# The four last stages of a two-layer network written into one block, with premultiplied matrices and dummy products

### What does this kernel compute?

```python
x = x + gb0 * experts(h)                                  # first layer, 64 experts
h = layernorm(x) * (1 + ca) + sa                          # stage 1
xn = h * rsqrt(mean(h * h) + 1e-5) * norm_w
# stage 2, for each direction (forward: channels 0-63, backward: channels 64-127, time reversed)
z, xBC, dt = split(xn_half @ in_w.T)
x_, B, C = silu(conv4(xBC) + conv_b)                      # conv over 4 tokens
dt = softplus(dt + dt_bias)                               # 2 heads
y = state_space_scan(dt, A, B, C, x_) + D * x_
y = rmsnorm(y * silu(z)) * gnorm_w
out = concat(y_f @ outp_f.T, y_b @ outp_b.T) @ op_w.T + op_b
x = x + ga * (h + out)
h = layernorm(x) * (1 + cb) + sb                          # stage 3
prob = softmax(h @ w_router + b_router)                   # stage 4
mask = top4_of_16(prob)
y = (relu(h @ w1.T + b1) * repeat(mask, 32)) @ w2.T + b2
x = x + gb * y
```

### What was edited?

The four blocks are gone; their work is appended to each engine's program inside the experts' block (`window_tail`), in the experts' PSUM banks, and the waits between the stages are semaphores alone. The double norm takes its second mean square without the normalised rows: with u the centred input and r1 its inverse root, mean(h²) is r1²·mean(c1²u²) + 2·r1·mean(c1·s1·u) + mean(s1²), where the sums come from three small products on the squares and the input, and the constants from GpSimd. The mixer's output is multiplied ahead with the output matrix, the gate and the centring matrix (`GCI`, `OCG`, `ZW`), so that the products of `YN` add straight into the centred input of the next norm (`d3`); a second pair of products gives the uncentred one (`o_ps`). The router's logits are taken from `D3` before the reciprocal root is applied, with the layer's scale premultiplied into `wr` and `w1`. The mask of the blocks is added as a product of -3e38 into the hidden pre-activation before the relu, and the relu is shared by ScalarE and VectorE. Jobs of the mixer go in the order z, B, C, x. Seventeen dummy products stand in seven waits (`TAIL_FILL`); before, twenty stood in the waits of the two norms (`FILL`) and none in the mixer and the feed-forward part.

```diff
...
+TAIL_FILL = (3, 3, 3, 1, 3, 2, 2)
...
+def window_prepared(nc, g, m, f, sb, sem, small):
...
+    def gpsimd_last(pool):
+        mul = ALU.mult
+        gate, centre, shape = z.G1.broadcast_to([P, P]), z.C2, [WT, WTILES, WT]
+        nc.gpsimd.tensor_tensor(z.GCI[:, 0, :], g.center[:, :], gate, mul)
+        nc.gpsimd.tensor_tensor(z.GCI[:, 1, :], g.ident[:, :], gate, mul).then_inc(z.s_pre, 1)
+        pool.wait_ge(m.s_load, 16 * m.loads)
+        nc.gpsimd.tensor_tensor(z.kept[:, :, :], g.ident[0:WT, 0:WT].unsqueeze(1).broadcast_to(shape),
+                                m.exists[0:WT, :].unsqueeze(2).broadcast_to(shape), mul).then_inc(z.s_kept, 1)
+        nc.gpsimd.tensor_tensor(z.gob[:, :], z.G1, g.vec["op_b"], mul)
+        nc.gpsimd.tensor_tensor(z.gb2[:, :], z.G2, g.vec["b2"], mul).then_inc(z.s_kept, 1)
+        pool.wait_ge(f.s_load, 16 * f.loads)
+        nc.gpsimd.tensor_tensor(z.wr[:, :], f.wr[:, :], centre.broadcast_to([P, BLOCKS16]), mul)
+        nc.gpsimd.tensor_tensor(z.w1[:, :], f.w1[:, :], centre.broadcast_to([P, HID1]), mul).then_inc(z.s_w1, 1)
...
+    def tensor(pe):
+        pe.wait_ge(z.s_columns, 2)
+        nc.tensor.matmul(z.fixed_ps[:, 0:1], g.center[:, :], z.crossed[:, :], start=True, stop=True)
+        nc.tensor.matmul(z.fixed_ps[:, 1:2], g.ones[:, :], z.meansq[:, :], start=True, stop=True).then_inc(z.s_fixed, 1)
...
+def window_tail(nc, g, w, m, f, z, banks, sb, sem, out):
...
+    JOBS = (3, 1, 2, 0)
...
+    def tensor(pe):
+        idle = gates[:, 1, :]
+
+        def scale_mixer_weights(dr):
+            rows = slice(HD * dr, HD * (dr + 1))
+            return nc.tensor.matmul(z_ps[dr], m.wp[rows, :], OCG[rows, :, :].rearrange("k a b -> k (a b)"),
+                                    start=True, stop=True)
+
+        pe.wait_ge(s_x, 1)
+        nc.tensor.matmul(d2, g.center[:, :], w.X[:, :], start=True, stop=True).then_inc(s_d, 1)
+        for t in range(WTILES):
+            nc.tensor.matmul(ms2[:, t, 2:3], w.X[:, t * WT:(t + 1) * WT], z.fixed[:, 0:1], start=True, stop=True)
+        fill(nc, g, idle, TAIL_FILL[3])
+        pe.wait_ge(s_sq, 1)
+        for t in range(WTILES):
+            mm = nc.tensor.matmul(ms2[:, t, 0:2], SQ2[:, t * WT:(t + 1) * WT], z.squares[:, :], start=True, stop=True)
+        mm.then_inc(s_ms, 1)
+        pe.wait_ge(z.s_pre, 1)
+        nc.tensor.matmul(ocg_ps, m.op[:, :], z.GCI[:, :, :].rearrange("o a b -> o (a b)"), start=True, stop=True).then_inc(s_ocg, 1)
+        pe.wait_ge(s_inv, 1)
+        for t in range(WTILES):
+            mm = nc.tensor.matmul(r1[:, t * WT:(t + 1) * WT], R1[:, t:t + 1].broadcast_to([WT, P]), g.ident[0:WT, 0:WT],
+                                  start=True, stop=True)
+        mm.then_inc(s_r, 1)
+        pe.wait_ge(s_ocgev, 1)
+        for dr in range(DIRS):
+            mm = scale_mixer_weights(dr)
+        mm.then_inc(s_z, 1)
+        fill(nc, g, idle, TAIL_FILL[0])
+        pe.wait_ge(z.s_kept, 1)
+        pe.wait_ge(s_inv, 2)
+        for t in range(WTILES):
+            mm = nc.tensor.matmul(r2[:, t * WT:(t + 1) * WT], R2[:, t:t + 1].broadcast_to([WT, P]), z.kept[:, t, :],
+                                  start=True, stop=True)
+        mm.then_inc(s_r, 1)
+        fill(nc, g, idle, TAIL_FILL[1])
...
+        pe.wait_ge(s_xb, 2)
+        nc.tensor.matmul(d3, g.center[:, :], XB[:, :], start=True, stop=False, skip_group_check=True)
...
+        fill(nc, g, idle, TAIL_FILL[4])
+        pe.wait_ge(s_wt, 1)
+        for dr in range(DIRS):
+            for t in range(TS):
+                for h in range(2):
+                    mm = nc.tensor.matmul(w_ps[dr][HD * h:HD * (h + 1), t * P:(t + 1) * P],
+                                          WT2[:, dr, t, h:h + 1].broadcast_to([P, HD]), g.ident[:, :], start=True, stop=True)
+            mm.then_inc(s_wb, 1)
+        for dr in range(DIRS):
+            pe.wait_ge(s_yn, dr + 1)
+            mm = nc.tensor.matmul(d3, ZW[:, dr, 0, :], YN[:, dr, :], start=False, stop=(dr == DIRS - 1), skip_group_check=True)
+        mm.then_inc(s_d3, 1)
+        fill(nc, g, ups[:, 0, :], TAIL_FILL[2])
+        pe.wait_ge(s_sq3, 1)
+        for t in range(TS):
+            mm = nc.tensor.matmul(ms3[:, t:t + 1], SQ3[:, t * P:(t + 1) * P], g.mean_col[:, :], start=True, stop=True)
+        mm.then_inc(s_ms3, 1)
+        pe.wait_ge(z.s_w1, 1)
+        pe.wait_ge(s_d3c, 1)
+        for t in range(TS):
+            mm = nc.tensor.matmul(lg[:, t, :], D3[:, t * P:(t + 1) * P], z.wr[:, :], start=True, stop=True)
+        mm.then_inc(s_lg, 1)
+        fill(nc, g, ups[:, 0, :], TAIL_FILL[5])
+        pe.wait_ge(s_r3, 1)
+        for t in range(TS):
+            mm = nc.tensor.matmul(r3[:, t * P:(t + 1) * P], R3[:, t:t + 1].broadcast_to([P, P]), g.ident[:, :],
+                                  start=True, stop=True)
+        mm.then_inc(s_rs3, 1)
+        for dr in range(DIRS):
+            mm = nc.tensor.matmul(o_ps, ZW[:, dr, 1, :], YN[:, dr, :], start=(dr == 0), stop=(dr == DIRS - 1))
+        mm.then_inc(s_o, 1)
+        fill(nc, g, ups[:, 0, :], TAIL_FILL[6])
+        pe.wait_ge(s_xn3, 1)
+        for c in range(CH):
+            nc.tensor.matmul(h_ps[c], z.w1[:, c * P:(c + 1) * P], XN3[:, :], start=True, stop=False, skip_group_check=True)
+        pe.wait_ge(s_mk, 1)
+        for t in range(TS):
+            mm = nc.tensor.transpose(mt_ps[:, t, :], MK[:, t, :], f.identb[:, :])
+        mm.then_inc(s_mt, 1)
+        pe.wait_ge(s_mev, 1)
+        for c in range(CH):
+            nc.tensor.matmul(h_ps[c], f.sel[:, c * P:(c + 1) * P], MKT[:, :, :].rearrange("e t k -> e (t k)"),
+                             start=False, stop=True, skip_group_check=True).then_inc(s_hw, 1)
+        for c in range(CH):
+            pe.wait_ge(s_hr[c % 2], c // 2 + 1)
+            mm = nc.tensor.matmul(y_ps, f.w2[:, c, :], HR[:, c, :], start=(c == 0), stop=(c == CH - 1))
+        mm.then_inc(s_y, 1)
...
+    def scalar(act):
+        nc.scalar.preload_act_table(ACT.Sqrt)
+        act.wait_ge(s_d, 1)
+        nc.scalar.activation(SQ2[:, :], d2, ACT.Square).then_inc(s_sq, 1)
+        act.wait_ge(s_ms, 1)
+        nc.scalar.activation(ST1[:, :], ms2[:, :, 0], ACT.Sqrt, bias=g.eps5[0:WT]).then_inc(s_root, 1)
+        act.wait_ge(s_ocg, 1)
+        nc.scalar.activation(OCG[:, :, :].rearrange("k a b -> k (a b)"), ocg_ps, ACT.Copy).then_inc(s_ocgev, 1)
+        act.wait_ge(s_t, 3)
+        nc.scalar.activation(ST2[:, :], T2[:, :], ACT.Sqrt, bias=z.fixed[0:WT, 1:2]).then_inc(s_root, 1)
+        nc.scalar.preload_act_table(ACT.Exp)
+        act.wait_ge(s_z, 1)
+        for dr, gain in enumerate((g.vec["gn_f"], g.vec["gn_b"])):
+            nc.scalar.activation(ZW[:, dr, :, :].rearrange("k a b -> k (a b)"), z_ps[dr], ACT.Identity, scale=gain).then_inc(s_zev, 1)
...
+        act.wait_ge(s_xz, 1)
+        nc.scalar.activation(SQ[:, 0, :], XZ[:, 0, :], ACT.Square).then_inc(s_sqz, 1)
+        nc.scalar.preload_act_table(ACT.Sqrt)
+        act.wait_ge(s_v, FLAG_STEPS + 5)
+        nc.scalar.activation(ST[:, :, :], MS[:, :, :], ACT.Sqrt, bias=g.eps5).then_inc(s_st, 1)
+        act.wait_ge(s_d3, 1)
+        nc.scalar.activation(SQ3[:, :], d3, ACT.Square).then_inc(s_sq3, 1)
+        act.wait_ge(s_ms3, 1)
+        nc.scalar.activation(ST3[:, :], ms3, ACT.Sqrt, bias=g.eps5).then_inc(s_st3, 1)
+        nc.scalar.preload_act_table(ACT.Exp)
+        act.wait_ge(s_l, 1)
+        nc.scalar.activation(V[:, :, :], V[:, :, :], ACT.Exp).then_inc(s_exp, 1)
+        act.wait_ge(s_mt, 1)
+        nc.scalar.activation(MKT[:, :, :], mt_ps, ACT.Copy).then_inc(s_mev, 1)
...
+    def vector(dve):
...
+        nc.vector.scalar_tensor_tensor(out=w.X[:, :], in0=acc[:, 0:WIN], scalar=g.mod[:, 0, 5, 0:1], in1=w.X[:, :],
+                                       op0=ALU.mult, op1=ALU.add).then_inc(s_x, 1)
+        dve.wait_ge(s_sq, 1)
+        nc.vector.tensor_copy(D[:, :], d2).then_inc(s_dc, 1)
+        dve.wait_ge(s_root, 1)
+        nc.vector.reciprocal(R1[:, :], ST1[:, :]).then_inc(s_inv, 1)
+        dve.wait_ge(s_inv, 1)
+        nc.vector.tensor_tensor(T2[:, :], R1[:, :], ms2[:, :, 1], ALU.mult).then_inc(s_t, 1)
+        dve.wait_ge(s_t, 1)
+        nc.vector.tensor_tensor(T2[:, :], T2[:, :], ms2[:, :, 2], ALU.add).then_inc(s_t, 1)
+        dve.wait_ge(s_t, 2)
+        nc.vector.tensor_tensor(T2[:, :], T2[:, :], R1[:, :], ALU.mult).then_inc(s_t, 1)
+        dve.wait_ge(s_dc, 1)
+        dve.wait_ge(s_r, 1)
+        nc.vector.scalar_tensor_tensor(out=Hd[:, :], in0=D[:, :], scalar=z.C1, in1=r1, op0=ALU.mult, op1=ALU.mult).then_inc(s_hd, 1)
+        dve.wait_ge(s_root, 2)
+        nc.vector.reciprocal(R2[:, :], ST2[:, :]).then_inc(s_inv, 1)
+        dve.wait_ge(s_hd, 1)
+        nc.vector.tensor_scalar(w.H[:, :], Hd[:, :], z.S1, None, ALU.add).then_inc(s_h, 1)
+        dve.wait_ge(s_h, 1)
+        dve.wait_ge(s_r, 2)
+        nc.vector.scalar_tensor_tensor(out=w.U[:, :], in0=w.H[:, :], scalar=g.vec["norm_w"], in1=r2,
```

(85 more changed lines are left out.)

524 lines of the change are left out of this document (240 added, 284 removed).

### What does the profiler show before the change?

How to read it: one execution, slowest core, us unless ns; L and a number is a source line. 1 busy time by engine, 2 the same in 40 slices (tenths; PEclk the granted TensorE clock), 3 DMA queues, 4 the chain that set the end, 5 groups by cost and what they waited for, 6 DMA issues and landing times. The chain is left out here.

```text
span 210.6 us, 3707 instructions; the slowest of 8 cores (208.6 to 211.2 us)
## 1 busy us (share of the span) xinstructions
PE 183.7 (87%) x1277; PEld 144.9 (69%) x1277; DVE 101.1 (48%) x352; ACT 94.9 (45%) x239; POOL 78.4 (37%) x116
## 2 busy tenths in 40 slices
PE   7998999999969899778899999999997799569760
PEld 2754587778758688655788999999974468444430
DVE  0202488789951414314963656566582144431430
ACT  5134203387744326536775556555513259404600
POOL 0000446787998121200585966556570000000000
PEclk9999999999985555899999999999999878656855
DMA  5999999100000000009992000000000000000001
GB/s 94 278 285 243 300 270 270 57 3 2 5 0 3 0 0 5 0 12 301 295 327 114 2 3 0 2 3 0 0 3 0 0 2 0 5 0 0 0 3 31
DMA packets 6087, 15.36 MB, mean 73 GB/s; under 512 B 2656, under 2 KB 4080, under 8 KB 5552
## 3 DMA queue, kind: packets, MB, share of 16 engines
q1 hardware_dynamic: 5776, 15.01, 24.7%
q10 hardware_dynamic: 288, 0.07, 0.1%
HBM read 14.95 MB, written 0.13 MB: 72 GB/s over the span
## 5 line engine op out<-in xcount | busy, mean ns | idle before, releaser
L2459 ACT ACTIVATE own_SG<-own_g_ps 128x264 f32<-128x264 f32 x46 | 18.0, 390 | 19.6 <-PE own_g_ps L2374 19.6
L2467 POOL TENSOR_TENSOR own_eWL<-own_W_late,own_eWH 128x256 fp32r<-128x256 f32 x28 | 20.6, 734 | 12.9 <-ACT own_eWH L2450 12.9
L2575 DVE TENSOR_TENSOR own_TP<-own_SG,own_u_ps 128x264 f32<-128x264 f32 x34 | 14.6, 429 | 20.1 <-ACT own_SG L2459 20.1
L2113 PEld LDWEIGHTS own_qk_bank<-own_wU,own_wqk 128*128 128x128 f32 x96 | 17.4, 271 | 5.5 <-issue 4.9
L2372 PE MATMUL own_g_ps<-own_Hh,own_eWH 128*128 128x264 f32 x46 | 19.4, 422 | 1.7 <-ACT own_SG L2459 0.6
L2113 PE MATMUL own_qk_bank<-own_wU,own_wqk 128*128 128x128 f32 (+1 forms) x96 | 19.4, 357 | 0.5 <-PEq L1871 0.3
L2569 DVE TENSOR_TENSOR own_TP<-own_TP,own_rb_ps 128x264 f32<-128x264 f32 x44 | 17.6, 421 | 0.0
L2306 ACT ACTIVATE own_PR<-own_s_bank,own_NM 128x80 f32<-128x80 f32 x48 | 11.7, 326 | 12.4 <-DVE own_NM L2203 12.3
L2260 POOL TENSOR_TENSOR own_eWL<-own_eW,own_eWH 128x256 fp32r<-128x256 f32 x14 | 9.8, 723 | 17.5 <-ACT own_eWH L2320 17.5
L2608 PE MATMUL own_acc<-own_TP,own_W_late 128*128 128x264 f32 x56 | 15.4, 389 | 0.5 <-DVE own_TP L2569 0.5
L2234 POOL TENSOR_TENSOR own_S<-own_S,own_cs 128x256 f32<-128x256 f32 x16 | 13.6, 853 | 4.2 <-DVE own_S L2188 4.2
(11 more groups left out here) (261 smaller groups left out, 405.3 us busy)
## 6 DMA issues: line engine op xcount, KB each, us to landing
own_W_late<-in_wm SPq DMA_DIRECT2D x1, 3840.0 KB, 20.4
own_eW<-in_wm SPq DMA_DIRECT2D x2, 768.0 KB, 7.9
own_eW<-in_wm SPq DMA_DIRECT2D x1, 1536.0 KB, 14.3
own_W_late<-in_wm SPq DMA_DIRECT2D x1, 1536.0 KB, 8.5
own_wqk<-in_wqk SPq DMA_DIRECT2D x1, 1024.0 KB, 7.9
own_wc<-in_cws SPq DMA_DIRECT2D x1, 768.0 KB, 14.3
own_wv<-in_wv SPq DMA_DIRECT2D x1, 512.0 KB, 10.1
own_wo<-in_wo SPq DMA_DIRECT2D x1, 512.0 KB, 10.6
```

What stands on the lines that cost most here:

```text
L2113: mm = nc.tensor.matmul(qk_bank[:, i % 2, h, 0:width(n, i)], a.wqk[:, 2 * i + h, :], queries(n, w.U) if is_query(i) else tokens(n), start= ...
L2459: nc.scalar.activation(SG[:, c % SGS, :], g_ps[:, c % GATES, :], ACT.Silu).then_inc(s_silu, 1)
L2467: nc.gpsimd.tensor_tensor(e.WL[:, c % SPLIT_SLOTS, :, :], loaded(c, slice(0, 2)), e.WH[:, c % SPLIT_SLOTS, :, :], ALU.subtract).then_inc(e ...
L2575: nc.vector.tensor_tensor(TP[:, c % RING, :], SG[:, c % SGS, :], u_ps[:, c % UPS, :], ALU.mult).then_inc(s_late, 1)
```

### How fast was the old version?

| | |
|---|---|
| time, median of 3 runs | 214.53 us (212.71 to 220.65) |
| profiled execution: time, span of its slowest core | 212.95 us, 211.2 us (core 6) |
| TensorE busy, whole span | 183.7 us (87%) |
| last product of the experts ends | 160.57 us |
| stage 1 (norm w2), about 161 to 171 us | granted clock 0.88 in 157 to 171 us |
| stage 2 (mixer), 171 to 189 us | TensorE busy 14.06 us, granted clock 0.75 |
| stage 3 (norm w3), 189 to 195 us | TensorE busy 5.35 us, granted clock 0.63 |
| stage 4 (blocks of the feed-forward part), 195 to 204 us | TensorE busy 6.91 us, granted clock 0.73 |
| store of the result is issued; end of the span | 204.40 us; 211.2 us |

### What was expected?

From the experts' last product to the store, a serial chain of short steps and barriers was taken as the bound. Terms 3.9 + 1.4 + 3.0 + 2.9 = 11.2 us, plus perhaps 1 us of clock: 214.5 less 12 is 202.5 us, range 199.0 to 206.5.

### What happened to the run time?

Run time went down by 5.9%.

| | before | changed |
|---|---|---|
| time, median | 213.75 us (212.71 to 220.65, 4 runs) | 203.58 us (200.22 to 206.81, 4 runs) |
| ratio to before | | 0.9414 (95% interval 0.9286 to 0.9541) |
| profiled execution: time; span, core | 212.95 us; 211.2 us, core 6 | 200.22 us; 198.1 us, core 1 |
| tail, sum after the experts to issue of the store, that core | 160.61 to 204.40: 43.79 us | 161.62 to 191.98: 30.36 us |
| the same, median of the 8 cores | 44.27 us | 31.77 us |

A second comparison, in a later session, gave the ratio 0.9576 (0.9494 to 0.9658). The two intervals share 0.949 to 0.954, which would be 10 to 11 us of some 214.

What follows compares the result with a forecast made beforehand.

Steps and rivals of the forecast that it cites:

- Norm behind the experts: From the sum on VectorE to the mixer's first product: 10.55 us falls to about 6.7 us, 3.9 us less.
- Mixer: In the mixer, with z first and one square on VectorE, the two squares end about 1.4 us sooner.
- Mixer to last norm: After the mixer, output products deliver the centred input, so the square starts right at their end: 3.0 us less.
- Router: At the router, logits no longer wait for normalised rows, so the softmax starts after the reciprocal: 2.9 us less.
- Feed-forward: In the feed-forward part, ScalarE's last step of 0.47 us goes, but transposes queue behind hidden products: nothing gained.
- Clock: In the tail's stages, shorter waits and a few mixer dummies let some products run at full clock: perhaps 1 us less.
- GpSimd's added work: Strongest way to no gain: it delays the experts' products, and half clock in the tail gives back 8 us: 211 us.

### Why was the prediction right?

The change brought 203.58 us against 213.75, where 202.5 us within 199.0 to 206.5 was predicted.

**The main cause** is the shorter chain of dependent steps behind the experts, without block boundaries; the second is the clock that dummies and denser steps keep up. From the sum that ends the experts to the issue of the store the cores took 44.27 us before and 31.77 us after (medians). With three pieces of the algebra undone (two-pass norm, centring by a product of its own, logits and hidden products from the finished rows) in the same single block, that stretch was 40.56 us (of these 8.8 us more some 1.5 are dummies that stand in the way at half clock). With the four block boundaries put back alone it was 36.40 us. With both undone it was 45.09 us and the kernel took 215.68 us, 1.004 of the one before. So these two parts decide whether there is a gain; by the tails the algebra is about two thirds of it, by the times (209.04 and 208.74 us) they are about equal. The kernel with both undone isn't the old one: its norm is 2.3 us longer and its mixer 2.4 us shorter than before. With the seventeen dummies left out instead, the short chain's tail took 36.90 us and spent 20.5 us at the half clock, as much as the old tail of 44.27 us. The kernel took 208.02 us, 0.966 of the one before. So 7.4 of the 12.5 us of the tail come with the half-clock time unchanged, and 5.1 us with less of it; dummies added to the old kernel brought only 1.4 us.

Point by point:

- *Norm behind the experts, 3.9 us less, by counting the steps that stay at their old lengths.* Measured 10.55 us before and 6.59 us after on the slowest cores, 3.96 us less. About 1 us of that is clock: on the two old cores that ran it at 0.95 the norm took 9.51 us. The two-pass form in the new block still had 8.22 us on its best core.
- *Mixer, 1.4 us less up to its squares, through a new job order and one square on VectorE.* This term was mis-sized: the squares ended 9.71 us after the mixer's start before and 9.31 us after, 0.4 us less. VectorE's square (177.09) waits for ScalarE's first one, a wait that the new kernel has and that I had not counted. By the end of the mean squares it was 1.14 us less, since those products ran at a granted clock of 1.00 and not at 0.58.
- *Mixer to last norm, 3.0 us less, as the output products deliver the centred input.* From the end of the output products to the square 3.06 us passed before and 0.03 us after. With the algebra undone the stretch from the mean squares to that square was 2.7 us longer on the best core.
- *Router, 2.9 us less, as its logits don't wait for the normalised rows.* From the reciprocal to the mask's completion 6.28 us (192.40 to 198.68) became 2.84 us (183.90 to 186.74), 3.44 us less. From the exponential's start to the mask's completion it is 2.07 and 1.73 us, so 0.3 us come from softmax steps that no longer wait for each other (the two max steps took 0.26 us together in place of 0.40); those were not counted.
- *Feed-forward, nothing: one step of 0.47 us goes, and the transposes queue behind the hidden products.* 5.7 us from mask to store became 5.2 us on the slowest cores, but the old core ran there at 0.66. At a granted clock of 1.00 in both kernels the stretch from the mask's start grew from 4.82 to 5.42 us: the transposes wait 1.03 us for the hidden products, which is more than the step saves. The term was mis-sized by 0.6 us.
- *Clock, 1 us less.* This term was mis-sized the most. Three groups of products alone took 2.9 us less at the full clock (2.08 to 1.14, 1.98 to 1.09, 3.02 to 1.99 us). Leaving the dummies out lengthened the tail by 5.1 us, with 20.5 us at the half level in place of 3.4, and raised the time to 208.02 us. The chain's own length, by the least value of each stretch over the cores of the old kernel with and without added dummies, fell by at most 8.7 us, from 39.1 to 30.3; the medians fell by 12.5, so at least 3.8 us are clock. Part of it hides in the terms above, which took the old steps at the lengths that they had at half clock.
- *GpSimd's added work holds nothing up.* It premultiplies the tail's matrices while the experts run; the cores reached the end of the experts at 156.7 to 161.6 us, before at 157.8 to 160.7.

That the sum came out is partly luck: a clock term that was too low stood beside a mixer term and a feed-forward term that promised too much, and beside chain terms that held some of the clock's share. The tail's full 12.5 us also don't show in every comparison, since the second one gave 0.958, about 9 us. The profiles give no cause for that difference; the cores of one execution spread over 31.7 to 35.2 us of tail there, and the slowest sets the time.

The trace bears out what the Trainium skill says in TensorE: Matmul & The Clock Gate, Part 1 ("the default state is throttled, and activity releases the throttle"): in the changed kernel TensorE was busy for 2.11 of the first 2.74 us of the tail on one core, and the norm took its short 6.6 us on all eight cores of one execution and seven of another; with the boundaries back it was busy for 1.54 of them, and on seven of eight cores the norm took 9.3 us or more, at 0.57 behind these first 2.74 us on the one read here. The eighth, at 1.00 and 7.7 us with the same busy time, shows that the busy time at that place doesn't decide it alone.

What stays open: in least stretches the kernel with both parts undone is at 38.0 us and the old chain at 39.1, so about 1 us lies in neither part. The job order, the earlier table loads, the premultiplied gate, the mask as a product and the shared relu were not run apart, and both sums still hold some half-clock time. The split into 7.4 and 5.1 us holds for the dummies taken out of the finished kernel; taken in another order it can come out otherwise.

### What carries over to other kernels?

In a tail that is a chain of steps of 0.2 to 1 us on five engines, list the chain and remove steps from it: move sums in front of the normalisation, fold constant matrices into one, take products of rows that aren't normalised yet and scale the small result. Each removed step saves its length and the wait in front of it (at full clock the norm took 8.22 us in two passes and 6.59 in one), and here the denser chain also kept TensorE's clock up (1.00 in the norm, where with the boundaries back it was 0.67 to 0.82 on seven of eight cores). Put the dummies in last, as they paid more where the chain was already short (1.8 to 5.3 us of time in the new kernel, 1.4 us in the old one), and compare cores of one execution before a difference is put down to the program.
